# Attention projections taken from the raw embedding, with the 192 channels divided 96 and 96

## What was changed

The first norm is no longer applied to the rows. The raw embedding is transposed and projected. The mean is removed from the weights' rows instead (`M`, before the centring by head), so the projection of a row's mean vanishes. The row's scale `rn` drops out of the queries and keys, whose norm per head takes it up, with the small constant corrected by `share`. For the values, `rn` is multiplied in when they are copied out (`C`). The roots move from DVE to POOL. The value weights are loaded untransposed, centred and turned on PE (`U`). The channels lie as 96 and 96 in place of 128 and 64, where the two projections with 64 rows of a pair of tiles ran side by side on PE. Positions and tokens of the late tiles are added by POOL and DVE in place of PE and ACT. The order of the words in `START` and `PLAN` is new; the later lines of `PLAN` are rearranged and not shown.

```diff
@@ -96,56 +96,56 @@
 START = """
-e0 i p0 e1 K0 T0 p1 d d t0 t1 P02 z0 d d d N0 d N1 T1 t2 d d K1 t3 A0 P22 N2 N3 q0 r0 B0 r1 S02 p2 q1 A2 n0 u0 n1
-d w0 v0 p3 v1 B2 u1 w1 k0 q2 D0 z1 k1 r2 D1 r3 E0 q3 E1 T2 s T3 C0 u2 S22 u3 t4
+d d d d d M0 e0 T0 i d p0 t0 K0 K1 e1 p1 A0 t1 d P02 q0 B0 T1 r0 r1 q1 S02 z0 A2 u0 w0 q2 n0 n1 v0 v1 u1 d w1 t2
+B2 k0 D0 z1 q3 k1 E0 M1 t3 D1 J2 J3 z2 E1 p2 r2 s r3 T2 U0 p3 P22 C0 u2 S22
...
-PE_JOBS = "ABCDEFGHIXYWfOV"
+PE_JOBS = "ABCDEFGHIXYWfOVU"
...
-        hn = sb("hn", [P, TB, C])
-        hnT = sb("hnT", [P, TH, 3, P])
+        hT = sb("hT", [KC, TH, 4, P])
+        y_sb = sb("y_sb", [P, TB, C])
...
-        wqk_nat, wqk = sb("wqk_nat", [KC, 4, C + CB]), sb("wqk", [P, 2, 2 * C])
-        wv, cen = sb("wv", [P, 2, C]), sb("cen", [KC, KC])
+        wqk_nat, wqk = sb("wqk_nat", [KC, 4, C]), sb("wqk", [KC, 2, 2 * C])
+        row_mean = sb("row_mean", [KC, 6])
+        wv, cen = sb("wv", [KC, 2, C]), sb("cen", [KC, KC])
...
-                return hnT[:, t // 2].rearrange("p k n -> p (k n)"), bank(job)[:, 0:3 * P]
+                return hT[:, t // 2].rearrange("p k n -> p (k n)"), bank(job)[0:KC]
+            if kind == "U":
+                return wv[:].rearrange("p k o -> p (k o)"), bank(job)[0:KC, 0:2 * C]
...
-            sp.dma_start(wqk_nat[:, :, 0:C], wqkv[0:2 * C].rearrange("(r p) c -> p r c", p=KC)).then_inc(wqk_loaded, 16)
+            sp.dma_start(wqk_nat[:], wqkv[0:2 * C].rearrange("(r p) c -> p r c", p=KC)).then_inc(wqk_loaded, 16)
...
-            sp.dma_start(wv[:, 0], wv_t[0:P]).then_inc(wv_loaded, 16)
-            for rows in (slice(0, CB), slice(CB, P)):
-                sp.dma_start(wv[rows, 1], wv_t[P:C]).then_inc(wv_loaded, 16)
+            sp.dma_start(wv_nat, wqkv[2 * C:3 * C].rearrange("(r p) c -> p r c", p=KC)).then_inc(wv_loaded, 16)
...
-            def late_roots():
-                y, v, w, u = rn[:, TH:TB], vn[:, TH:TB], wn[:, TH:TB], wn2[:, TH:TB]
-                pool.wait_ge(variances_ready, 1)
+            def first_roots(first, n, turn):
+                here = slice(first, first + n)
+                y, v, w, u = rn[:, here], vn[:, here], wn[:, here], un[:, here]
+                pool.wait_ge(variances_ready, turn + 1)
...
-            def first_norm(t):
-                for to, of in parts_of(t):
-                    last = nc.gpsimd.tensor_tensor(hn[:, t, to], h_all[:, t, of],
-                                                   mv[:, t, 0:1].broadcast_to([P, of.stop - of.start]), ALU.subtract)
-                link(last)
-                nc.gpsimd.tensor_tensor(hn[:, t], hn[:, t], rn[:, t:t + 1].broadcast_to([P, C]), ALU.mult
-                                        ).then_inc(late_hn_ready, 1)
+                nc.gpsimd.tensor_tensor(y, y, w, ALU.mult).then_inc(rooted, 1)
+            def add_positions(i):
+                pool.wait_ge(pos_loaded[2], 16)
+                for t in (2 * i, 2 * i + 1):
+                    pool.wait_ge(tok_gathered[t], 16)
+                pair = tok_rows[:, 2 * i:2 * i + 2]
+                nc.gpsimd.tensor_tensor(pair, pair, pos_sb[:, 2 * i:2 * i + 2], ALU.add).then_inc(pos_added, 1)
+            def centre_values():
+                pool.wait_ge(value_means, 1)
+                nc.gpsimd.tensor_tensor(wv_nat, wv_nat, row_mean[:, 4:6].unsqueeze(2).broadcast_to([KC, 2, C]),
+                                        ALU.add).then_inc(values_centred, 1)
...
-            def doubled_rows():
-                act.wait_ge(wqk_loaded, 16)
-                nc.scalar.activation(wqk_nat[:, :, C:C + CB], wqk_nat[:, :, P:C], ACT.Copy).then_inc(doubled, 1)
             def centred_weights(k):
                 act.wait_ge(cen_mm, k + 1)
-                nc.scalar.activation(wqk[:, k], centred_psum(k), ACT.Copy).then_inc(centred, 1)
-            def embedded_pair(i):
-                act.wait_ge(late_mm, i - 1)
-                nc.scalar.activation(h_all[:, 2 * i:2 * i + 2].rearrange("p t c -> p (t c)"), pair_psum(i), ACT.Copy
-                                     ).then_inc(late_embedded, 1)
+                nc.scalar.activation(wqk[:, k], centred_psum(k)[0:KC], ACT.Copy).then_inc(centred, 1)
...
                 dst, src = copies(kind, t)
-                nc.scalar.activation(dst, src, ACT.Copy).then_inc(job_act[kind], 1)
+                if kind == "C":
+                    act.wait_ge(rooted, rooted_for(t))
+                    nc.scalar.activation(dst, src, ACT.Copy, scale=rn[:, t:t + 1]).then_inc(job_act[kind], 1)
+                else:
+                    nc.scalar.activation(dst, src, ACT.Copy).then_inc(job_act[kind], 1)
...
+            def embed_late(i):
+                dve.wait_ge(placed_mm, i + 1)
+                dve.wait_ge(pos_added, i - 1)
+                tt(h_all[:, 2 * i:2 * i + 2], pair_psum(i).rearrange("p (t c) -> p t c", t=2),
+                   tok_rows[:, 2 * i:2 * i + 2], ALU.add).then_inc(late_embedded, 1)
...
-            def first_roots(first, n):
+            def first_variances(first, n):
                 here = slice(first, first + n)
                 dve.wait_ge(measured, first + n)
-                last = variances(first, n, st, mv, vn)
-                if first == TH:
-                    last.then_inc(variances_ready, 1)
-                else:
-                    link(last)
-                    rsqrt(rn[:, here], vn[:, here], wn[:, here])
-            def first_norm(t):
-                for to, of in parts_of(t):
-                    last = ts(hn[:, t, to], h_all[:, t, of], mv[:, t, 0:1], rn[:, t:t + 1], ALU.subtract, ALU.mult)
-                last.then_inc(hn_ready, 1)
+                variances(first, n, st, mv, vn).then_inc(variances_ready, 1)
+                link(ts(share[:, here], mv[:, here, 1], EPS / QK_SCALE ** 2, EPS * EPS / QK_SCALE ** 2, ALU.mult, ALU.add))
+            def centred_rows(i):
+                dve.wait_ge((wqk_loaded, wv_loaded)[i], 16)
+                nat, mean = ((wqk_nat, row_mean[:, 0:4]), (wv_nat, row_mean[:, 4:6]))[i]
+                link(nc.vector.tensor_reduce(mean, nat[:], X, ALU.add))
+                means = ts(mean, mean, -1.0 / C, None, ALU.mult)
+                if i == 1:
+                    means.then_inc(value_means, 1)
+                    return
+                link(means)
+                tt(nat[:], nat[:], mean.unsqueeze(2).broadcast_to([KC, 4, C]), ALU.add).then_inc(rows_centred, 1)
...
-                link(ts(vq[:, here], vq[:, here], 1.0 / (D * QK_SCALE ** 2), EPS / QK_SCALE ** 2, ALU.mult, ALU.add))
+                for t in range(first, first + n):
+                    last = ts(vq[:, t], vq[:, t], 1.0 / (D * QK_SCALE ** 2), share[:, t:t + 1], ALU.mult, ALU.add)
+                link(last)
...
+                if kind == "C":
+                    dve.wait_ge(rooted, rooted_for(t))
+                    ts(dst, src, rn[:, t:t + 1], None, ALU.mult).then_inc(job_out[kind], 1)
+                else:
+                    nc.vector.tensor_copy(dst, src).then_inc(job_out[kind], 1)
...
-                              start=(t == 0 or i < TH // 2), stop=i < TH // 2)
-                if i < TH // 2:
-                    last.then_inc(placed_mm, 1)
-                    return
-                pe.wait_ge(pos_loaded[2], 16)
-                mm(pair_psum(i), ident[:], pos_sb[:, 2 * i:2 * i + 2].rearrange("p t c -> p (t c)"),
-                   start=False, stop=False)
-            def tokens(i):
-                for t in (2 * i, 2 * i + 1):
-                    pe.wait_ge(tok_gathered[t], 16)
-                mm(pair_psum(i), ident[:], tok_rows[:, 2 * i:2 * i + 2].rearrange("p t c -> p (t c)"),
-                   start=False, stop=True).then_inc(late_mm, 1)
+                              start=True, stop=True)
+                last.then_inc(placed_mm, 1)
             def centre(k):
-                pe.wait_ge(wqk_loaded, 16)
+                pe.wait_ge(rows_centred, 1)
                 pe.wait_ge(ident_ready, 2)
-                if k == 1:
-                    pe.wait_ge(doubled, 1)
                 for r in range(4):
-                    last = mm(centred_psum(k)[:, r * KC:(r + 1) * KC], wqk_nat[:, r, k * P:(k + 1) * P], cen[:],
+                    last = mm(centred_psum(k)[0:KC, r * KC:(r + 1) * KC], wqk_nat[:, r, k * KC:(k + 1) * KC], cen[:],
                               start=True, stop=True)
                 last.then_inc(cen_mm, 1)
...
-                pe.wait_ge(centred, 2) if kind == "B" else pe.wait_ge(wv_loaded, 16 * 3)
+                pe.wait_ge(centred, 2) if kind == "B" else pe.wait_ge(*out_of(("U", (0,))))
                 w, width = (wqk, 2 * C) if kind == "B" else (wv, C)
                 to = [bank((kind, (t + i,)))[:, 0:width] for i in range(2)]
                 for i in range(2):
                     wait_for_bank((kind, (t + i,)))
-                    mm(to[i], hnT[:, t // 2, 2 * i], w[:, 0], start=True, stop=False)
-                for i, rows in enumerate((slice(0, CB), slice(CB, P))):
```

(93 more changed lines are left out.)

16 lines of the change are left out of this document (4 added, 12 removed).

## The program it belongs to

```python
h = segm_table[seg] + pos + token_table[tok]            # (1024, 192) per core
h = h + attention(layernorm(h))                         # 12 heads of 16
h = h + quantised_ffn(layernorm(h))                     # 192 -> 768 -> gelu -> 192

def attention(x):
    q, k, v = split(x @ qkv_weight.T)
    q = layernorm_per_head(q) * D ** -0.5               # over the 16 channels, eps 1e-5
    k = layernorm_per_head(k)
    return (softmax(q @ k.T) @ v) @ proj_weight.T
```

## Where the time went without the edit

| | before |
|---|---|
| median time | 175.05 us |
| the profiled execution's own time | 174.01 us |
| its span, slowest core | 172.2 us |
| PE busy | 148.9 us (86%) |
| ACT busy, of it exponentials | 123.9 us (72%), 92.3 us |
| DVE busy | 102.4 us (59%) |
| POOL busy | 39.2 us (23%) |
| chain that ended last, by engine | PE 63%, DVE 13%, ACT 12% |

### Profiler output for the unedited kernel

The page is one execution under the profiler, slowest core; times in us unless marked ns, Lnnn a source line. Parts: engine busy times, 40 slices in busy tenths (PEclk is TensorE's granted clock), DMA queues, the critical chain, the costliest instruction groups (busy, mean ns, idle before and its releaser), DMA issues.

```text
span 172.2 us, 3898 instructions; the slowest of 8 cores (170.6 to 172.2 us)
## 1 busy us (share of the span) xinstructions
PE 148.9 (86%) x1556; PEld 79.1 (46%) x1556; DVE 102.4 (59%) x338; ACT 123.9 (72%) x161; POOL 39.2 (23%) x61
## 2 busy tenths in 40 slices
PE   0199898898899999999999999999998899988441
PEld 0099574463344544334445564434532253558320
DVE  4118979972153897872424447822485996536892
ACT  2210237699885799999998699898989999940290
POOL 4874002026800000458693000040002000000200
PEclk9999999999999999999999999999999999999975
DMA  3888859200000000000000000000000000000022
GB/s 43 166 154 119 117 110 184 66 0 4 0 0 4 2 0 4 2 4 2 4 0 0 4 0 4 0 4 0 0 4 0 0 6 0 0 4 0 0 91 91
DMA packets 3721, 5.13 MB, mean 30 GB/s; under 512 B 1100, under 2 KB 2968, under 8 KB 3704
## 3 DMA queue, kind: packets, MB, share of 16 engines
q1 hardware_dynamic: 3152, 4.09, 10.7%
q0 software_dynamic: 384, 0.79, 4.3%
q10 hardware_dynamic: 168, 0.01, 0.1%
HBM read 4.10 MB, written 0.79 MB: 28 GB/s over the span
## 4 chain that ended last, share of the span: by engine, by line
PE 63%; DVE 13%; ACT 12%; issue 3%; DMA 3%; POOL 3%; ACTq 1%; DVEq 0%
PE ps_o L1139 23%; PE ps_s L1108 13%; ACT probs L647 5%; ACT gelu L657 4%; DMA gelu<-in_L_tok_segm_table 3%; PE ps_j L1183 3%; PE ps_s L1077 3%; PE ps_j L1252 3%; PE ps_j L1210 2%; PE ps_j L1185 2%; PE ps_j L1287 2%; PE ps_s L1046 2%; PE ps_j L1222 1%; DVE kT L855 1%; DVE vq L815 1%
## 5 line engine op out<-in xcount | busy, mean ns | idle before, releaser
L647 ACT ACTIVATE probs<-ps_s 128x1024 f32<-128x1024 f32 x96 | 92.3, 1026 | 9.2 <-PE ps_s L1108 8.5
L1139 PE MATMUL ps_o<-probs,v_sb 128*32 128x256 f32 x768 | 53.4, 386 | 1.0 <-DVE qk_n L834 0.8
L1108 PE MATMUL ps_s<-qT,kT 64*128 64x256 f16 (+1 forms) x320 | 34.4, 295 | 1.5 <-ACT probs L647 1.1
L1139 PEld LDWEIGHTS ps_o<-probs,v_sb 128*32 128x32 f32 x768 | 19.0, 109 | 20.5 <-issue 10.5
L1108 PEld LDWEIGHTS ps_s<-qT,kT 64*128 64x128 f16 x320 | 11.3, 94 | 26.2 <-ACT probs L647 12.5
L574 POOL TENSOR_TENSOR h_all<-h_all,b_row 128x384 f32<-128x384 f32 (+1 forms) x3 | 4.1, 1353 | 66.4 <-DVE xq L944 66.4
L554 POOL TENSOR_TENSOR stack<-qk_n,stack 128x384 f16<-128x384 f32 x6 | 5.5, 925 | 44.5 <-DVE stack L843 25.9
L953 DVE TENSOR_SCALAR gelu<-gelu,ia,qlo 128x256 f32<-128x256 f32 (+1 forms) x18 | 7.6, 452 | 1.8 <-ACT gelu L657 1.8
L521 POOL DMA_INDIRECT o_nat<-in_L_tok_token_table,idx x8 | 7.8, 972 | 3.2 <-issue 1.9
L1210 PE MATMUL ps_j<-ident_h,stack 128*128 128x128 f16 x96 | 7.6, 220 | 0.7 <-DVE stack L849 0.3
L657 ACT ACTIVATE gelu<-ps_j,b_sb,s_sb 128x256 f32<-128x256 f32 (+1 forms) x14 | 8.0, 675 | 0.1
(11 more groups left out here) (189 smaller groups left out, 217.6 us busy)
## 6 DMA issues: line engine op xcount, KB each, us to landing
w_nat<-in_L_ffn_w SPq DMA_DIRECT2D x2, 576.0 KB, 12.3
h_all<-in_positions SPq DMA_DIRECT2D x2, 192.0 KB, 5.1
hn<-in_positions SPq DMA_DIRECT2D x1, 384.0 KB, 4.7
gelu<-in_L_ffn_alpha_a SPq DMA_DIRECT2D x1, 384.0 KB, 6.9
out<-h_all SPq DMA_DIRECT2D x1, 384.0 KB, 2.4
out<-h_all SPq DMA_DIRECT2D x2, 192.0 KB, 1.9
wqk_nat<-in_L_attn_qkv_weight SPq DMA_DIRECT2D x1, 288.0 KB, 5.9
wp<-in_proj_weight_t SPq DMA_DIRECT2D x1, 144.0 KB, 12.7
```

Source lines behind the costliest of these rows:

```text
L647: nc.scalar.activation(probs[:, u % PROBS, 2 * pair:2 * pair + 2], ps_s[:, 2 * pair:2 * pair + 2], ACT.Exp, scale=SCORE_SCALE).then_inc(ex ...
L1108: last = mm(to, kT[rows, head // 2, m * P:(m + 1) * P], qT[rows, head // 2, first:first + width], start=True, stop=True)
L1139: last = mm(ps_o[32 * j:32 * (j + 1), columns], v_sb[:, m, (GH * group + j) * VE:(GH * group + j) * VE + 2 * D], src, start=(n == 0 and ha ...
```

## On the chip

The kernel now needs 1.6% more time.

The changed kernel takes 177.75 us (median of 4 runs, 176.91 to 181.07); the kernel before took 174.96 us beside it (4 runs, 174.52 to 175.2). The ratio is 1.0162, with a 95% interval from 1.0119 to 1.0205: slower, where the prediction has 172.3 us and faster. The profiled execution took 177.52 us.

The account below looks back on a forecast made before the run. Bounds: a serial chain from embedding to first keys until the first scores at 31.05 us, then PE. Sum: 175.05 - 4.3 (shorter start) + 2.15 (more PE work) - 0.6 (late tiles' wait) = 172.3 us, range 169.9 to 174.7 us.

Parts of the forecast that it names:

- transposes and their copy can follow the embedding at once: Start: after the change nothing stands between embedding and transposes, so the chain to the first scores shortens by about 4.3 us.
- A second step: After the first scores: 2.15 us lost to added PE work, less 0.6 us for late tiles no longer awaiting normed rows.
- the first projection at 15.2 us: Start: estimated time of the first projection, which started at 19.63 us before; its four products then take 3.1 us.
- the first scores 4.3 us earlier: End of the serial chain from the embedding: first scores near 26.7 us in place of 31.05 us.
- 2.15 us for more work on PE: After first scores: added projections, value products, transposes and turned value weights, less 0.9 us of late sums; counted in full.
- 0.6 us back: Late tiles: they no longer wait for their normed rows on POOL, so 0.6 us comes off.
- The named terms: PE after first scores: projections 1.3 us, value products 0.8, fourth transposes 0.3, turned value weights 0.65, late sums 0.9 saved.
- a late pair's projections: PE after the first scores: two late query and key projections cost 0.65 us more each, 1.3 us.
- a pair of value products: PE after the first scores: four value projections take 1.62 in place of 0.81 + 0.60 us, 0.8 us together.
- The rival: POOL's row delays values and late embedding; start gains 2 us, PE and ACT lose 2.5: 175.6 us. Slower overall: chance 0.11.

## Afterwards

### Why the prediction was wrong

The prediction was 172.3 us, 2.75 us faster; measured was 177.75 against 174.96 us, 2.8 us slower. The mechanism it summed is there, on the cores of one die. The step that failed is "transposes and their copy can follow the embedding at once", taken as true on all eight cores. On the die that sets the time they can't: on the slowest core the copy starts 4.0 us after the end of the transposes. A second step was mis-sized: of the gain at the start the prediction gave back 1.55 us on the way to the end, and the three undisturbed cores gave back 2.6 to 5.3 us.

**The main cause: with POOL's later gathers under way, PE's signals arrive 2 to 5 us late on the cores of one die, and the change moved the signals that set the start into that stretch.** On the slowest core PE multiplies the second block of weights at 9.91 us, as elsewhere, and ACT copies the product at 15.51 us; on a core of the other die at 11.11 us. The kernel before waits for signals of PE up to 11.8 to 13.2 us, which are on time, and then for none until its second weight product, begun at 15.9 to 17.6 us, since PE runs fillers in between. The changed kernel needs three in that stretch: the second weight product, the segments of tiles 2 and 3, and the first transposes. With the gathers replaced by plain loads no signal was late on any core, and the kernel took 172.6 us against 173.46 before (ratio 0.9979, in place of 1.0162). The difference of the ratios, 1.8%, is 3.2 us. That is an upper estimate of the price, from two chips: the replacement also frees POOL of 8.1 us of issuing. With only the last four gathers issued after the early embedding the signals were on time on all eight cores too. And the kernel before, with nothing changed but its second weight product moved up, has late signals on three cores of one die (on one of them ACT's copy starts 2.9 us after the end of the product). It took 177.32 us against 174.15, a ratio of 1.0133 whose interval, 0.9997 to 1.0269, reaches 1; cores without a late signal ended up to 1.5 us later too.

**The start.** The prediction had the first projection at 15.2 us and the first scores 4.3 us earlier, near 26.7 us. On an undisturbed core the projection starts at 12.87 us, the scores at 24.64 us and the first exponential 5.5 us earlier than before: more than predicted, and by chance this hides part of the next miss. On the slowest core the projection starts at 16.54 us, runs at half clock for 5.49 us, after PE had idled through the wait, and the scores come at 31.72 us. Its first exponential starts at 32.4 us, 1.8 us later than before. In place of 4.3 us gained, 1.8 us were lost on the core that counts.

**The way from the first exponential to the ninth.** The prediction took 2.15 us for more work on PE and gave 0.6 us back. On the undisturbed core the lead falls from 5.5 to 0.9 us by the ninth exponential, 4.6 us, and is 1.4 us at the end. The named terms were too large, not too small: a late pair's projections went from 2.40 to 2.85 us, 0.45 us more where 0.65 was taken, and a pair of value products from 1.45 to 1.57 us, 0.12 us more where 0.2 was taken. What was missing:

- PE, with less to do in the start (5.58 us busy of 8 between 24 and 32 us, 7.31 before), idles, and between 22 and 40 us its granted clock falls to half on five of the eight cores, for 3.4 or 6.8 us. With plain loads two cores, alike up to the second exponential, part here: the one at clock 0.54 and 0.61 ends at 170.9 us, the one at 1.00 at 168.6 us. With fillers in the gaps the clock stayed up on five cores, which ended within 0.8 us of each other, but no earlier than the changed kernel's best (169.5 against 169.3 us).
- POOL finds the values' roots behind the low part of the queries. With the roots first, an undisturbed core ended at 167.7 us, against 168.6 us for a core without it whose clock stayed up too.
- The second scores wait 1.51 us for DVE's late embedding. That this costs time is not shown: with the sums back on PE the second exponential followed the first by 5.8 us, against 5.2 us.

**The rival.** The prediction's way to 175.6 us was POOL holding back the values and the late embedding. Its order on POOL costs some 0.9 us, but the kernel that mends it took 176.68 us against 173.12 before, since cores with late signals set the time. The 175.6 us it gave was nearer to the measured time by luck: the start gained 5.5 us on undisturbed cores, not 2, and gained nothing on the core that counts for another reason. Putting the late embedding back on PE took 180.12 us against 173.46, and on an undisturbed core its ninth exponential came at 42.1 us against 41.0 to 41.4: that move is no loss.

**What stays open.** By which path the gathers hold back PE's signals, and why on the cores of one die only (in different runs the first or the second), no run shows. The overlap with the gathers is not enough by itself, as the kernel before has it with its signals of 10.4 to 13.2 us on time. Records of semaphore updates are missing from the trace on the very die that has the late signals; whether both have one cause, or the recording itself takes part, is not shown. Nor was the kernel before run with plain loads. The division of the second loss among clock, roots and DVE is not exact, as each run moved more than one. Without late signals the change would come out about even (ratio 0.9979 with plain loads), not 2.75 us faster.

### What to carry to other kernels

When a change moves the first dependent handoffs of one engine to others to an earlier time, ask what else is in flight at that time, and look at the cores one by one: three cores here got the whole predicted gain at the start (4.5, 5.5 and 4.8 us), and the time was that of the others. Where a receiver starts microseconds after its producer's record and the profile names "remote", compare the same line across cores before a wait is believed to be work. And work taken from PE during a start is not free if PE then idles: the granted clock of the next stretch belongs in the sum.

### What the runs showed of the hardware that was not expected

- A finished matmul is not a finished signal. On core 5 of the changed kernel the transposes' record stands at 11.27 to 11.87 us and ACT starts their copy at 15.90 us; the update of the semaphore itself is recorded at 15.61 us. In the kernel before with five fillers ahead, DVE's sum on one core starts 4.4 us after PE's record. The Trainium skill, in "Perfetto Trace Analysis", section "Tensor Engine Instruction (MATMUL, LD_WEIGHTS)", says that the end which the profiler gives for a matmul is computed, and that acknowledgement and semaphore update follow after it. The trace agrees that they lie outside the record; on an undisturbed core the copy starts 0.03 us after the record's end (12.22 after 11.59 + 0.60 us), on core 5 4.0 us after it.
- Late signals showed in eight of the nine profiled kernels that issue gathers between some 10 and 14 us, on one to four cores of one die; the ninth is the kernel before. They showed on none of the sixteen cores of the two kernels that issue none there.
- A trace can lose records of semaphore updates on one die alone: with gathers, 9 to 24 on each of its four cores and none on the other die; with plain loads, none on eight cores.
- The clock's price is seen in one line: the same eight products take 2.85 us at a granted clock of 1.00 and 5.49 us where it is at half, after PE had idled from about 12.3 to 16.5 us. The Trainium skill, in "TensorE: Matmul & The Clock Gate", section "Part 1: The HAM clock gate (the "warmup" mystery)", says that the gate knows an idle state of 1.2 GHz and a busy one of 2.4 GHz. The trace agrees: 5.49 over 2.85 is 1.93.
